# Orders of their own for group 0 and the last two groups, and the first two blocks' codes as int32 over SyncE's queue

### What does this kernel compute?

```python
def dequant(codes, scales): return (codes - 8) * repeat(scales, 128, axis=0)   # one scale for 128 rows
q, k, v = (x @ dequant(c, s) for each)      # 32 query heads, 8 key/value heads, width 128
q, k = rope(q), rope(k)                     # even and odd columns turned against each other
attn = softmax(q @ k.T * 128**-0.5 + causal)
x = layernorm(x + (attn @ v) @ dequant(o_codes, o_scales))
x = layernorm(x + xattn(k=ctx, q=x, v=ctx)) # scores between channels of 64-row sequences
x = layernorm(x + down(silu(x @ Wg.T * ag) * (x @ Wu.T * au)) * ad)   # ternary weights, inner width 1376
```

### What was edited?

Each group gets its list from `OWN` if it has one there (groups 0, 6 and 7), else from `AT`, which has new numbers, as have `BEGIN` and `ONCE`. Group 0's first piece of codes is no longer loaded by GpSimd. SyncE loads its two blocks as plain int32 into `r2`, which is unused until the cross attention, one block behind each half of x, and VectorE's centering reads int32 and writes float16. The identity and the mask move from ScalarE's queue to the end of these loads on SyncE's, and the rotary table has a semaphore of its own. On ScalarE the first conversion of the output scales comes between the two halves of x.

```diff
+I32 = mybir.dt.int32
 AT = { 
-    "project": (0.00, 6.74, 13.04, 23.92, 34.07, 38.83, 40.90, 43.82, 63.53, 67.22, 76.86, 80.92),
+    "project": (0.00, 1.23, 4.00, 18.41, 25.64, 27.75, 40.51, 43.41, 50.10, 63.80, 71.54, 76.49),
...
-    "output": (266.18, 285.85, 298.29, 342.74),
+    "output": (267.54, 298.81, 320.56, 334.00),
...
 }
+OWN = {
+    0: {
+        "project": (0.00, 10.98, 13.07, 42.02, 43.33, 48.55, 54.79, 58.39, 58.82, 67.83, 76.38, 114.65),
...
+        "center": (-48.63, 6.11, 59.77),
...
+    },
+    6: {
...
+        "center_out": (91.26,),
+        "scale_low": (209.43,),
+        "scale_high": (233.40,),
...
+        "turn_p": (229.43,),
+        "copy_p": (227.87,),
+        "values": (255.00,),
+        "split_high": (262.64, 264.49),
+        "split_low": (212.55, 284.07),
+        "output": (265.03, 268.40, 293.69, 384.61),
+        "load": (26.54,),
+    },
+    7: {
+        "project": (0.00, 18.23, 18.37, 32.38, 38.91, 47.78, 48.48, 69.23, 87.23, 90.61, 95.74, 102.34),
...
+        "sum": (-10.57, -5.14, 1.51, -0.84, 17.49, 20.09, 43.00, 46.85, 48.97,
+                51.51, 55.72, 57.29, 58.57, 66.75, 70.80, 70.79, 209.77, 214.19),
...
+        "center_out": (205.93,),
+        "scale_low": (245.76,),
...
+        "swap_k": (130.09,),
+        "finish_k": (100.90,),
...
+        "scores": (155.10,),
...
+        "values": (243.97,),
...
+        "output": (300.79, 308.74, 340.04, 343.48),
...
+    },
+}
-BEGIN = (0.00, 96.30, 195.20, 293.42, 391.70, 489.90, 588.23, 686.58)
-ONCE = {"residual_0": 90.00, "residual_1": 122.00, "mask": 1.56, "context": 793.36, "context_turned": 959.65, "context_low": 858.63, "context_turned_low": 902.04}
+BEGIN = (0.00, 123.67, 227.87, 332.13, 436.41, 541.30, 638.64, 744.73)
+ONCE = {"residual_0": 122.67, "residual_1": 127.67, "mask": 8.06, "context": 730.66, "context_turned": 968.43, "context_low": 800.41, "context_turned_low": 997.71}
@@ -248,6 +348,7 @@
         cpl = late[:, 4 * TILES * HID + 3 * HID:4 * TILES * HID + 6 * HID].rearrange("p (a f) -> p a f", a=3)
         un = pt[:].rearrange("p a t c -> p a (t c)").rearrange("p a (n c) -> p a n c", n=KC)
         r2 = sb("r2", [P, TILES, HID], F32)
+        codes = r2[:].rearrange("p t f -> p (t f)").bitcast(I32)
         x1h, x1l = (a[:].rearrange("p k c -> p (k c)").rearrange("p (t f) -> p t f", t=TILES) for a in (xh, xl))
 
         x2 = late32[:, TILES * HID:2 * TILES * HID].rearrange("p (t f) -> p t f", t=TILES)
@@ -276,6 +377,7 @@
         x_in = [sem("x_in0"), sem("x_in1")]
         residual_added = sem("residual_added")
         const_in, scale_in, s32_in = sem("const_in"), sem("scale_in"), sem("s32_in")
+        table_in, codes_in, first_centered = sem("table_in"), [sem("codes_in0"), sem("codes_in1")], sem("first_centered")
         ctx_in, ctx_turned_in, small_in = sem("ctx_in"), sem("ctx_turned_in"), sem("small_in")
         consts, xh_ready, xl_ready, centered = sem("consts"), sem("xh_ready"), sem("xl_ready"), sem("centered")
         sums, act_scaled = sem("sums"), sem("act_scaled")
@@ -356,12 +458,18 @@
                 q_all[:, par, 2 * pair:2 * pair + 2, :].rearrange("p h (s q) -> p h s q", s=SEQS),
                 table[:, 2 + m, :].unsqueeze(1).unsqueeze(1).to_broadcast([P, 2, SEQS, SEQ]), ALU.mult)
 
+        def block_cols(i):
+            return slice(i * BLOCK_W, (i + 1) * BLOCK_W)
+
         block = ctx.enter_context(nc.Block())
 
         @block.sync
         def _(sp):
-            for arrived, ks in zip(x_in, X_HALVES):
-                sp.dma_start(x32[:, ks, :], x_t[:, ks, :]).then_inc(arrived, 16)
+            for i, ks in enumerate(X_HALVES):
+                sp.dma_start(x32[:, ks, :], x_t[:, ks, :]).then_inc(x_in[i], 16)
+                sp.dma_start(codes[:, block_cols(i)], w_qkv[0, :, block_cols(i)]).then_inc(codes_in[i], 16)
+            for dst, src in ((ident, ident_d), (mask32, mask_d)):
+                sp.dma_start(dst[:], src).then_inc(const_in, 16)
             sp.wait_ge(s_split, 2)
             sp.dma_start(s_parts[0].rearrange("m g (h n) -> (g h) m n", h=REP), s16[:]).then_inc(s_sent, 16)
 
@@ -390,6 +498,8 @@
             def load_qkv(g):
                 width = QKV_W // len(w_in[g])
                 for i, arrived in enumerate(w_in[g]):
+                    if g == 0 and i == 0:
+                        continue
                     cols = slice(i * width, (i + 1) * width)
                     pool.dma_start(w[:, g, cols], w_qkv[g, :, cols]).then_inc(arrived, 16)
 
@@ -420,7 +530,7 @@
                 elif what == "cross_q":
                     pool.wait_ge(block_sum, BLOCKS * g + QUERY[2 * i + 1] + 1)
                     if g == 0:
-                        pool.wait_ge(const_in, 48)
+                        pool.wait_ge(table_in, 16)
                     if g >= 1:
                         pool.wait_ge(q_swapped[i], 2 * g)
                     rotate(nc.gpsimd, q_js[:, i], par, i, 1).then_inc(q_crossed, 1)
@@ -481,14 +591,17 @@
         def _(act):
             act.dma_start(s32[:], s_out).then_inc(s32_in, 16)
             act.dma_start(sc_qkv[:], s_qkv).then_inc(scale_in, 16)
-            for dst, src in ((table, table_d), (ident, ident_d), (mask32, mask_d)):
-                act.dma_start(dst[:], src).then_inc(const_in, 16)
-            for arrived, ks in zip(x_in, X_HALVES):
-                act.wait_ge(arrived, 16)
+            act.dma_start(table[:], table_d).then_inc(table_in, 16)
+
+            def x_high(i):
+                ks = X_HALVES[i]
+                act.wait_ge(x_in[i], 16)
                 nc.scalar.activation(xh[:, ks, :], x32[:, ks, :], ACT.Copy).then_inc(xh_ready, 1)
 
+            x_high(0)
             act.wait_ge(s32_in, 16)
             nc.scalar.activation(s_top[:], s32[:], ACT.Copy, scale=S_UNIT).then_inc(s_top_ready, 1)
+            x_high(1)
             nc.scalar.activation(s_unit[:], s32[:], ACT.Copy, scale=S_UNIT).then_inc(s_top_ready, 1)
             act.wait_ge(s_top_ready, 1)
             nc.scalar.activation(s16[:, 0, :], s_top[:], ACT.Copy).then_inc(s_split, 1)
@@ -505,7 +618,7 @@
                     nc.scalar.activation(part[:, n % 3, 0, :], ring[2 * n % RING][:, 0:TOK], ACT.Copy,
                                          scale=sc_qkv[:, g, i, 0:1]).then_inc(act_scaled, 1)
                 elif what == "mask":
-                    act.wait_ge(const_in, 48)
+                    act.wait_ge(const_in, 32)
                     nc.scalar.activation(identb[:], ident[:], ACT.Copy)
                     nc.scalar.activation(ident_unit[:], ident[:], ACT.Copy, scale=S_UNIT)
                     nc.scalar.activation(mask[:], mask32[:].unsqueeze(1).to_broadcast([P, 8, SEQ]),
@@ -626,12 +739,16 @@
             for n, ks in enumerate(X_HALVES):
                 dve.wait_ge(xh_ready, n + 1)
                 nc.vector.tensor_tensor(xl[:, ks, :], x32[:, ks, :], xh[:, ks, :], ALU.subtract).then_inc(xl_ready, 1)
+                dve.wait_ge(codes_in[n], 16)
+                nc.vector.tensor_scalar(w[:, 0, block_cols(n)], codes[:, block_cols(n)], -8.0, None,
+                                        ALU.add).then_inc((first_centered, centered)[n], 1)
             dve.wait_ge(scale_in, 16)
             for what, g, i in order("center", "sum", "scale_low", "scale_high", "cross_k", "cos_k", "cos_q",
                                     "finish_k", "top", "inverse", "split_low"):
                 par = g % 2
                 if what == "center":
-                    center(g, i)
+                    if g or i:
+                        center(g, i)
                 elif what == "sum":
 
                     block_i, c = i // REST, i % REST + 1
@@ -674,7 +791,7 @@
                 elif what in ("cross_k", "cos_k"):
                     dve.wait_ge(block_sum, BLOCKS * g + K + 1)
                     if g == 0:
-                        dve.wait_ge(const_in, 48)
+                        dve.wait_ge(table_in, 16)
                     m, out, done = (1, k_js[:], k_crossed) if what == "cross_k" else (0, k_rot[:, par], k_rotated)
                     if what == "cross_k" and g >= 1:
                         dve.wait_ge(k_swapped, 2 * g)
@@ -851,7 +968,10 @@
                 par = g % 2
                 if what == "project":
                     block_i, half = i // 2, i % 2
-                    pe.wait_ge(centered, PIECES * g + block_i // PIECE + 1)
+                    if g == 0 and block_i == 0:
+                        pe.wait_ge(first_centered, 1)
+                    else:
+                        pe.wait_ge(centered, PIECES * g + block_i // PIECE + 1)
                     unit_n = 2 * BLOCKS * g + i
                     free_bank(unit_n)
                     pe.wait_ge(xl_ready, half + 1)
@@ -902,7 +1022,7 @@
                     pe.wait_ge(block_sum, BLOCKS * g + V + 1)
                     pe.wait_ge(exp_ready, 2 * g + 2)
                     if g == 0:
-                        pe.wait_ge(const_in, 48)
+                        pe.wait_ge(const_in, 32)
```

(130 more changed lines are left out.)

### What does the profiler show before the change?

How to read it: one execution, slowest core, us unless ns; L and a number is a source line. 1 busy time by engine, 2 the same in 40 slices (tenths; PEclk the granted TensorE clock), 3 DMA queues, 4 the chain that set the end, 5 groups by cost and what they waited for, 6 DMA issues and landing times.

```text
span 213.9 us, 4581 instructions; the slowest of 8 cores (209.1 to 213.9 us)
## 1 busy us (share of the span) xinstructions
PE 184.8 (86%) x1544; PEld 126.2 (59%) x1544; DVE 167.8 (78%) x368; ACT 139.6 (65%) x369; POOL 87.2 (41%) x99
## 2 busy tenths in 40 slices
PE   7187776879999999999999979999699888999970
PEld 2055564656856766767667546444377776787840
DVE  0369989999999999999999985426898986443384
ACT  3426669789699598697795995741699974433420
POOL 8306264272473462552634543127478731000002
PEclk9979999999999999999999996799999999999997
DMA  5999999999799999999992710004999950000002
GB/s 121 164 176 165 170 162 234 151 233 184 137 136 179 182 183 159 190 253 170 209 171 61 139 62 0 0 3 64 148 152 152 193 111 0 3 0 3 0 3 98
DMA packets 7942, 26.32 MB, mean 123 GB/s; under 512 B 1168, under 2 KB 1616, under 8 KB 7920
## 3 DMA queue, kind: packets, MB, share of 16 engines
q0 software_dynamic: 3744, 14.81, 42.9%
q1 hardware_dynamic: 3552, 10.83, 23.1%
q10 hardware_dynamic: 624, 0.39, 0.9%
HBM read 40.25 MB, written 0.59 MB: 191 GB/s over the span
## 4 chain that ended last, share of the span: by engine, by line
PE 71%; DVE 9%; ACT 7%; issue 6%; DMA 4%; POOL 1%; POOLq 0%; DVEq 0%; ACTq 0%
PE ring L861 10%; PE ring L862 9%; PE ps_s L897 7%; PE acc L882 6%; PE acc L883 6%; PE acc L884 6%; DMA w<-in_w_qkv 4%; PE ps_o L926 3%; PE acc L1021 2%; PE acc L994 2%; ACT prob L524 2%; PE ring L972 2%; PE acc L1022 2%; PE ring L1013 2%; PE ring L1012 2%
## 5 line engine op out<-in xcount | busy, mean ns | idle before, releaser
L861 PE MATMUL ring<-xh,w 128*128 128x256 f16 x192 | 46.0, 277 | 13.8 <-issue 8.5
L661 DVE SCALAR_TENSOR_TENSOR part<-ring,sc_qkv,part 128x256 f32<-128x256 f32 x96 | 45.1, 476 | 3.1 <-ACT part L505 2.3
L862 PE MATMUL ring<-xl,w 128*128 128x256 f16 x192 | 46.0, 277 | 0.0
L505 ACT ACTIVATE part<-ring,sc_qkv 128x256 f32<-128x256 f32 x48 | 23.2, 484 | 25.8 <-PE ring L862 25.6
L430 POOL TENSOR_TENSOR q_rot<-q_rot,q_sw 128x512 f32<-128x512 f32 x16 | 20.9, 1306 | 39.2 <-ACT q_sw L533 29.8
L861 PEld LDWEIGHTS ring<-xh,w 128*128 128x128 f16 x192 | 19.4, 101 | 27.6 <-issue 18.8
L354 POOL TENSOR_TENSOR q_js<-q_all,table 128x512 f32<-128x512 f32 x16 | 20.3, 1270 | 24.2 <-DVE q_all L661 23.5
L882 PE MATMUL acc<-wo,oh 128*128 128x512 f16 x64 | 25.3, 395 | 0.1
L883 PE MATMUL acc<-wo_low,oh 128*128 128x512 f16 x64 | 25.3, 395 | 0.0
L884 PE MATMUL acc<-wo,ol 128*128 128x512 f16 x64 | 25.2, 394 | 0.0
L524 ACT ACTIVATE prob<-ps_s,top 128x64 f32<-128x64 f32 x64 | 19.4, 331 | 2.7 <-DVE top L701 2.6
(11 more groups left out here) (143 smaller groups left out, 461.4 us busy)
## 6 DMA issues: line engine op xcount, KB each, us to landing
s_rows<-s_parts SPq DMA_DIRECT2D x8, 1024.0 KB, 18.6
w<-in_w_qkv POOLq DMA_DIRECT2D x6, 768.0 KB, 16.1
wo<-in_w_out POOLq DMA_DIRECT2D x8, 512.0 KB, 18.5
w<-in_w_ffn POOLq DMA_DIRECT2D x5, 768.0 KB, 18.3
w<-in_w_qkv POOLq DMA_DIRECT2D x6, 256.0 KB, 12.0
x<-in_x_t SPq DMA_DIRECT2D x2, 256.0 KB, 4.8
x<-in_ctx_nat SPq DMA_DIRECT2D x1, 512.0 KB, 19.5
ct<-in_ctx_tr SPq DMA_DIRECT2D x1, 512.0 KB, 23.3
```

What stands on the lines that cost most here:

```text
L505: nc.scalar.activation(part[:, n % 3, 0, :], ring[2 * n % RING][:, 0:TOK], ACT.Copy, scale=sc_qkv[:, g, i, 0:1]).then_inc(act_scaled, 1)
L661: nc.vector.scalar_tensor_tensor(out, ring[(2 * n + c // 2) % RING][:, c % 2 * TOK:(c % 2 + 1) * TOK], sc_qkv[:, g, block_i, c:c + 1], par ...
L861: nc.tensor.matmul(out, lhs, by_sequence(xh[:, c, :]), start=True, stop=False)
L862: m = nc.tensor.matmul(out, lhs, by_sequence(xl[:, c, :]), start=False, stop=True)
```

### What were the times without the change?

| | |
|---|---|
| median of 3 runs | 214.49 us (214.45 to 215.43) |
| profiled execution, its own time | 215.74 us |
| its span, slowest core (core 7) | 213.9 us; the cores 209.1 to 213.9 |
| mean granted TensorE clock of the cores | 0.966 to 0.988 |
| busy: TensorE, VectorE, ScalarE, GpSimd | 184.8, 167.8, 139.6, 87.2 us |
| DMA | 26.32 MB moved, mean 123 GB/s |
| chain that ended last: TensorE, VectorE, ScalarE, issue, DMA | 71, 9, 7, 6, 4% |

### What was predicted before the run?

The prediction took VectorE as the bound once the groups run, and summed 214.5 less 1.0 us at the start and 1.9 us at the end of the attention part to 211.6 us, range 208.2 to 215.2.

### Did it help?

New time over old: 1.0334, so slower.

| | before | after |
|---|---|---|
| median time | 214.75 us (4 runs) | 221.78 us (4 runs, 221.50 to 223.06) |
| ratio after to before | | 1.0334, 95% interval 1.0286 to 1.0383 |
| profiled execution, its own time | 215.74 us | 221.75 us |
| its span, slowest core | 213.9 us (core 7) | 219.9 us (core 1); the cores 215.8 to 219.9 |
| mean granted TensorE clock of the cores | 0.966 to 0.988 | 0.934 to 0.960 |

The change makes the kernel 3.3% slower. The lines of the changed kernel that answer to the earlier trace rows are these, from the timeline of the start on its slowest core (start us, us, engine, line, operation, tiles, idle before).

A forecast was written before the change was run, and what follows sets the result against it.

The forecast's parts named there:

- VectorE as the bound: Once the groups run, VectorE limits the kernel, busy 19.86 of 20 us, with TensorE at 19.37 beside it.
- time ahead of the first sum survives: Start of the attention part: time won before VectorE's first sum, which starts at 12.27, is kept to the end.
- The start: Start of the attention part: second codes land between 10 and 13, first sum between 10.7 and 13.5; gain 1.0 us.
- group 0's own order would close holes: Start of the attention part: group 0's own order closes VectorE's holes, giving most of the 1.0 us gain.
- The end: Before and in group 7's scores: 1.0 us less TensorE waiting and 0.9 from the clock, a gain of 1.9 us.
- New orders for groups 1 to 5 have nothing to pack: Middle groups of the attention part: with VectorE nearly full, new orders have almost nothing to pack; no gain counted.
- The way to the other side: First sum 1.2 us later, low clock on group 7's values and outputs 1.5 us: about 217 us; slower given 0.16.

### Why was the prediction wrong?

**The outcome and its main cause.** The kernel became 3.3% slower, 221.78 us against 214.75, where 211.6 was forecast. The main cause is that the scale rows of the output weights came late, at 40.8 on the mean of the cores and not at 35.7, to a VectorE that the new order sent to them at 38.8. Up to 3.5 us of waiting there, and a granted TensorE clock that then fell on seven of eight cores, made the way from group 1's key to group 2's 4.0 us longer. The second cause is 1 MB of loads in one queue (two halves of x, two blocks of int32 codes) ahead of the first sum, which came 2.6 us later (13.95, not 11.31). With the conversions of the output scales alone moved ahead of x's second half, the kernel took 217.3 us: 4.5 of the 7 us were the late rows. With the new loads and the old orders it took 217.3 too, with the old loads and the new orders 215.1, which is not to be told from before. The two parts cost 2.9 and about 0.6 us singly and 7.2 together (ratios times the time before), so half of the loss is in their meeting.

**VectorE as the bound, time ahead of the first sum survives.** Right. With the new loads and the old orders the first sum was 2.6 us late and the kernel took 2.9 us longer.

**The start, counted as a gain of 1.0 us.** This is the step that failed. It had the second codes land between 10 and 13 and the first sum start between 10.7 and 13.5; on the mean of the cores the codes were centered at 13.56 and the first sum started at 13.95, 2.6 us later than before, a loss in place of a gain. The pace, 2.5 to 3 us for 256 KB, was right: from the first half of x, used at 5.04 on the mean, to the second codes it was 2.8 us a piece. But two such pieces behind a second half used at 7.38 land at 12.4 to 13.4, at the end of the forecast's range and beyond it. On the slowest core the DMA engines' share is 1.02 from 6 to 13 us and 1.08 from 13 to 20, and SyncE's four pieces share them with GpSimd's. The Trainium skill ("DMA: Bandwidth & Descriptors", "Queues, rings and completion order") says that each DMA engine takes turns between the queue rows that have work, and consumes a row's descriptors in ring order. The trace agrees on the order: a half of x behind codes was used at 11.90, in front of both blocks of codes at 7.61, and either way the last codes were centered at 14 to 15 on the slowest core. The other half of the guess, that group 0's own order would close holes, had no row behind it and found nothing: with the new orders alone the first key came at 20.20 on the mean, before at 19.64.

**What the prediction did not follow.** It put the scale rows at nothing, and this was the larger part. It traced x and the codes to the first sum and never asked who else waits for the second half of x. In both kernels ScalarE converts that half ahead of `s_unit`. From there the path is GpSimd's subtraction, the store, the load of the rows and VectorE's first scaling. On the slowest core the store went out at 14.30, before at 10.30; it took 8.3 us, the load of the rows 19.5, and VectorE could go on at 42.22. Nor did it ask what the new orders do to the same path: GpSimd's next load moved from about 28 us to 14. The late store alone, with the old orders, left the rows at 35.4, since their load then took 14.0 us on the mean; with the new orders it took 19.4.

The cost is above the wait: with waits of 3.5 us at most and 2.1 on the mean, the way from key 1 to key 2 grew by 4.0 us on the mean and by 6.7 on the slowest core (22.21 from 15.47). It went with the clock. In the changed kernel the core that waited 0.9 us kept a granted clock of 1.00 from 44 to 54 us and took 16.54 us; one that waited 1.2 us had 0.66 and took 19.18; the slowest, with 3.5 us, had 0.57. In the kernel before, and with only the loads or only the orders changed, it was 1.00 there on all eight cores. How much of the cost is the pause itself and how much the lower clock stays open, since no run held the one and changed the other.

**The end, counted as a gain of 1.9 us.** From less waiting ahead of group 7's scores 1.0 us was expected, and 0.9 from a clock that would no longer fall. The place was right and the size nearly so; part of the reason was wrong. From group 7's key to the first norm it took 17.76 us, 2.6 less than before on the mean, and group 7's scores followed the values products of group 6 with no idle time, at 137.41 and at full clock (timeline of the changed kernel; the 0.71 us behind them is a wait for the scaled output weights, now later):

```profile
...
137.41 1.89 PE L1017 MATMUL ps_s<-k_rot,q_rot 128*128 128x64 f32 x16
140.02 0.39 PE L1002 MATMUL acc<-wo,oh 128*128 128x512 f16 x1 [0.71 <-DVE wo L790]
...
```

But the recovered clock was read from core 7 alone. The windows of the kernel before on two cores show that this fall was core 7's (0.86 from 125 to 150 us, and 0.93 on core 4, while core 3 and five others had 1.00):

```profile
...
core 3: us, PE busy (x) PEld busy (x) DVE busy (x) ACT busy (x) POOL busy (x), PEclk, DMA share, GB/s
125.00:150.00 25.00, 21.67 (x120) 10.65 (x117) 15.39 (x26) 13.42 (x35) 11.23 (x12) 1.00 0.20 29
...
core 7: us, PE busy (x) PEld busy (x) DVE busy (x) ACT busy (x) POOL busy (x), PEclk, DMA share, GB/s
125.00:150.00 25.00, 23.31 (x111) 11.83 (x111) 12.95 (x22) 12.57 (x32) 10.11 (x11) 0.86 0.10 17
...
```

On the six cores without the fall the stretch still shortened by 2.2 us, on core 7 by 4.7. So the order paid on every core, and with the old loads it did too (17.87). Which of its moves paid, the centering and scaling of the output weights behind the key rotation or another, was not tried.

**New orders for groups 1 to 5 have nothing to pack.** They cost a little: from key 2 to key 6 it took 59.96 us against 59.19, and from key 6 to key 7 15.85 against 15.08; with the old loads and the new orders 60.04 and 15.58. Which steps cost it was not tried. It eats most of the 2.5 us that the tail gains, which is why orders alone show no difference.

**The way to the other side.** It was put at 217 us, by a first sum 1.2 us late and a low clock on group 7's values. The first half came true and more so (2.6 us); the second did not, since the clock stayed at 1.00 in the tail.

### What carries over to other kernels?

When a load is moved in a queue, list every step that waits for each load behind it, and follow the longest of those chains to its consumer, however far off: here the consumer was 30 us later and on another engine. On a full set of DMA engines a transfer's time is not its own (1 MB of rows took 14.0 or 19.4 us): count all bytes asked for ahead of the step, in all queues, those that a new order of steps moves too. And an engine that works in order should ask late for data from far: asked for four steps later, the same late rows cost 2.2 us less (219.57 against 221.78). Two changes can meet on one path and cost more than their sum (7.2 us where 2.9 and 0.6 stood apart), so try them apart and together.

### What did the runs show of the hardware?

Reading int32 and writing float16, VectorE's centering takes 0.43 us for 512 columns, as long as 1024 columns from float16 (0.42 us), so the two blocks cost 0.86 us and not 0.42.

A store of 64 KB to HBM took 6.3 to 8.3 us on the cores of the two kernels while the DMA engines were full, and 9.4 to 12.6 us where it was issued at 7 to 9 us, behind codes still on their way in the same queue. The Trainium skill ("DMA: Bandwidth & Descriptors", "Anatomy of one DMA — SWDGE (gpsimd) path") gives about 2 us as the fixed cost of a DMA from GpSimd's queue; this store is from SyncE's, and its time here is several times that.

A load of 1 MB from SyncE's queue, issued at 21.4 us on the mean in both kernels, took 12.5 to 14.9 us on the cores with the new loads and the old orders, where GpSimd issued its next load at 30 to 32 us, and 18.9 to 20.0 us with the whole change, where it had issued that load at 12 to 14 us.

TensorE's clock fell after it had little to do: on the slowest core it was busy 2.04 of 3.5 us and then 0.39 of 2.8 us, and the granted clock was 0.54 and 0.50 in the next 10 us, with TensorE busy throughout the last five of them.
